# A graph-attention and FP4 feed-forward kernel: a fourth PSUM bank for one projection, with the weight quantiser's scales moved from PSUM to SBUF

**Trace summary.** One profiled execution on the slowest core, in us unless ns is written; L12 is line 12 of the kernel. 1 busy time (PEld: TensorE's weight loads), 2 busy tenths in 40 slices (PEclk: granted clock), 3 DMA queues, 4 the chain that ended last, 5 costly groups with the idle time before them and its releaser, 6 DMA issues.

```text
span 632.3 us, 8405 instructions
## 1 busy us (share of the span) xinstructions
PE 544.5 (86%) x2261; PEld 379.9 (60%) x2262; DVE 495.7 (78%) x929; ACT 214.3 (34%) x459; POOL 171.2 (27%) x188
## 2 busy tenths in 40 slices
PE   2999978888879888882699999678979999999996
PEld 1888756666656665551478888435545555555552
DVE  5775788899878985557687878789988999999833
ACT  1013544455444543320555555123231232221210
POOL 0000677677777777750000000000000000000000
PEclk9999999999999999995599999897979999999999
DMA  9992455555545443330000099900001110011112
GB/s 286 264 234 70 121 159 167 158 176 158 161 145 143 129 120 105 106 94 1 0 0 0 0 221 198 325 4 0 2 0 32 34 32 28 6 33 32 32 34 65
DMA packets 33548, 61.28 MB, mean 97 GB/s; under 512 B 5103, under 2 KB 22124, under 8 KB 33522
## 3 DMA queue, kind: packets, MB, share of 16 engines
q1 hardware_dynamic: 25554, 38.85, 22.7%
q0 software_dynamic: 7968, 22.11, 13.1%
HBM read 50.20 MB, written 10.75 MB: 96 GB/s over the span
## 4 chain that ended last, share of the span: by engine, by line
PE 48%; POOL 22%; DVE 13%; issue 8%; DMA 7%; ACT 1%; SPq 1%; ACTq 0%; DVEq 0%; POOLq 0%
POOL arena L490 22%; PE psum L1483 13%; PE psum L1547 10%; PE psum L1567 8%; PE psum L1277 6%; DMA arena<-xl_table,idx 6%; PE psum L1527 5%; PE psum L1293 1%; PE psum L1536 1%; PE psum L1492 1%; DVE arena L836 1%; DVE arena L845 1%; DVE arena L844 1%; DVE arena L846 1%; DVE q_max L833 1%
## 5 line engine op out<-in xcount | busy, mean ns | idle before, releaser
L490 POOL DMA_INDIRECT arena<-xl_table,idx x166 | 161.1, 971 | 64.4 <-issue 48.5
L1381 PE MATMUL psum<-arena,slide 128*128 (+1 forms) x332 | 103.2, 392 | 11.8 <-DMA arena<-xl_table,idx 10.9
L1376 PE MATMUL psum<-xr_all,onehotT 125*128 x332 | 102.0, 388 | 0.1
L1547 PE MATMUL psum<-arena 128*125 128x352 f32 x320 | 99.1, 469 | 2.1 <-ACT arena L681 2.1
L961 DVE SCALAR_TENSOR_TENSOR msg<-psum,att_row 128x512 f32<-128x512 f32 x83 | 57.0, 687 | 46.7 <-PE psum L1381 46.3
L1483 PE MATMUL psum<-arena,scratch 128*125 (+1 forms) x332 | 90.7, 412 | 2.8 <-DVE arena L1083 2.8
L1547 PEld LDWEIGHTS psum<-arena 128*125 128x125 f32 x320 | 61.2, 192 | 40.9 <-issue 7.2
L498 POOL TENSOR_TENSOR r_y<-r_a,r_half 125x1 f32<-125x1 f32 x10 | 5.8, 582 | 285.9 <-DVE r_a L1179 285.9
L1381 PEld LDWEIGHTS psum<-arena,slide 128*128 128x128 f32 x332 | 59.7, 191 | 33.4 <-issue 15.2
L568 ACT ACTIVATE scratch<-psum,part_no 125x256 f32<-125x256 f32 x83 | 39.0, 470 | 99.1 <-PE psum L1366 96.8
L1483 PEld LDWEIGHTS psum<-arena,scratch 128*125 128x125 f32 x332 | 58.0, 194 | 10.8 <-issue 4.5
(11 more groups left out here) (226 smaller groups left out, 681.2 us busy)
## 6 DMA issues: line engine op xcount, KB each, us to landing
arena<-xT SPq DMA_DIRECT2D x5, 1000.0 KB, 12.1
arena<-x SPq DMA_DIRECT2D x5, 896.0 KB
arena<-x SPq DMA_DIRECT2D x1, 4480.0 KB
out<-arena SPq DMA_DIRECT2D x10, 448.0 KB
arena<-gu_table SPq DMA_DIRECT2D x1, 2816.0 KB, 38.9
arena<-xl_table,idx POOLq DMA_INDIRECT x166, 2.8
arena<-f_gu SPq DMA_DIRECT2D x5, 512.0 KB, 5.1
gu_table<-arena SPq DMA_DIRECT2D x5, 512.0 KB, 3.7
```

The lines of the kernel that those rows point to most:

```text
L490: nc.gpsimd.indirect_dma_start(out=gathered[:, s, :], out_offset=None, in_=xl_table[:, :], in_offset=bass.IndirectOffsetOnAxis(ap=idx[:, s ...
L1376: mm(messages_at(g)[:, u * HID:(u + 1) * HID], onehotT[:, g % SLOTS, u, :], xr_all[0:BN, bass.ds(columns[u], HID)], start=True, stop=False)
L1381: last = mm(messages_at(g)[:, u * HID:(u + 1) * HID], ident, row_at(arena[:, :], at if i is None else i * (2 * SPAN * ROW * WORD) + at, HI ...
L1547: last = mm(bank[5 + half][0:BN, 0:INTER], xqT[:, k, :], gu_sb[:, k, half * INTER:(half + 1) * INTER], start=(k == 0), stop=(k == KC - 1))
```

**Timings so far.**

| what | value |
|---|---|
| median of three runs | 633.1 us |
| the profiled execution's own time | 634.13 us |
| its span in the trace | 632.3 us |
| PE busy | 544.5 us (86%) |
| VectorE (DVE) busy | 495.7 us (78%) |
| ScalarE (ACT) busy | 214.3 us (34%) |
| GpSimd (POOL) busy | 171.2 us (27%) |
| granted TensorE clock, mean | 0.953 |

**Computes.**

```python
# x (1250, 1024), src/dst (20000,) sorted by dst; HID = 256, H = 4 heads of D = 64
def _L0_gnn_ref(x, edge_index, rms_w, W_down, Wl, Wr, att, W_up):
    ms = jnp.mean(jnp.square(x), axis=-1, keepdims=True)
    x = x * jax.lax.rsqrt(ms + EPS) * rms_w
    x = x @ W_down
    loop = jnp.arange(n, dtype=edge_index.dtype)
    src = jnp.concatenate([edge_index[0], loop])
    dst = jnp.concatenate([edge_index[1], loop])
    xl = (x @ Wl).reshape(n, H, D)
    xr = (x @ Wr).reshape(n, H, D)
    msg = xl[src] + xr[dst]
    act = jnp.where(msg > 0, msg, NEG_SLOPE * msg)
    e = jnp.einsum('ehd,hd->eh', act, att)
    m = jax.ops.segment_max(e, dst, num_segments=n)
    p = jnp.exp(e - m[dst])
    denom = jax.ops.segment_sum(p, dst, num_segments=n)
    alpha = p / (denom[dst] + 1e-16)
    out = jax.ops.segment_sum(alpha[..., None] * xl[src], dst, num_segments=n)
    return out.reshape(n, HID) @ W_up

def fp4_quant_dequant(x):                  # blocks of 16
    scale = jnp.max(jnp.abs(xb), axis=-1, keepdims=True) / 6.0
    scale = jnp.maximum(scale, jnp.float32(1e-12))
    xn = xb / scale
    idx = jnp.searchsorted(_MID, jnp.abs(xn))
    q = _GRID[idx] * jnp.sign(xn) * scale
...
x = x + _L0_gnn_ref(_layernorm(x, axis=-1), edge_index, ...)
x = x + ffn(_layernorm(x, axis=-1))        # h = silu(gate) * up; down; all linears through FP4
```

**Modification.** The list of PSUM banks that `right_rows` goes through gets a fourth entry, bank 5, and its waits are shifted by one to fit. The scales and inverse scales of the weight quantiser, which were kept in bank 5, are now kept in the SBUF tensors `q_scale` and `q_max`; the inverse overwrites the maxima.

```diff
-XR_BANKS = (4, 2, 3)
+XR_BANKS = (4, 5, 2, 3)
...
-        wq_scale, wq_inverse = bank[5][:, 0:NQ], bank[5][:, NQ:2 * NQ]
...
-                nc.scalar.activation(xr_sb[:, b, :], bank[XR_BANKS[b % 3]][0:BN, 0:HID], ACT.Copy,
+                nc.scalar.activation(xr_sb[:, b, :], bank[XR_BANKS[b % 4]][0:BN, 0:HID], ACT.Copy,
...
-                most, scale = block_numbers(kind, q_max), block_numbers(kind, wq_scale)
+                most, scale = block_numbers(kind, q_max), block_numbers(kind, q_scale)
...
-                mark(nc.vector.reciprocal(block_numbers(kind, wq_inverse), scale))
+                mark(nc.vector.reciprocal(most, scale))
...
-                nc.vector.tensor_tensor(in_blocks(kind, q_v), in_blocks(kind, q_in), per_element(kind, wq_inverse),
+                nc.vector.tensor_tensor(in_blocks(kind, q_v), in_blocks(kind, q_in), per_element(kind, q_max),
...
-                                        per_element(kind, wq_scale),
+                                        per_element(kind, q_scale),
...
-                if b >= 3:
-                    pe.wait_ge(xr_ready, b - 2)
-                elif b >= 1:
-                    pe.wait_ge(xl_ready, NB - 2 + b)
+                if b >= 4:
+                    pe.wait_ge(xr_ready, b - 3)
+                elif b >= 2:
+                    pe.wait_ge(xl_ready, NB - 3 + b)
                 for half in range(2):
-                    last = mm(bank[XR_BANKS[b % 3]][0:BN, 0:HID], hT[:, half, b * BN:(b + 1) * BN], wr_sb[:, half, :],
+                    last = mm(bank[XR_BANKS[b % 4]][0:BN, 0:HID], hT[:, half, b * BN:(b + 1) * BN], wr_sb[:, half, :],
                               start=(half == 0), stop=(half == 1))
```

**Effect.** The kernel now needs 0.69% more time.

The changed kernel takes 637.99 us (median of five runs, 636.33 to 638.59) against 633.1 us; the ratio is 1.0069, with a 95% interval of 1.004 to 1.0098. The profiled execution took 638.2 us, with a span of 636.4 us against 632.3. The 22 executions of the changed kernel that are on record with this result lie between 634.47 and 640.77 us, with a median of 637.7 us.

What follows compares the result with a forecast made beforehand. The prediction took GpSimd's issues to bound the gather stage and the fourth bank to give about nothing. A 5.9 us GpSimd loss, cut to 5.1 and then 3.9 us, gave 637.0 us, range 633.0 to 641.0.

Steps and rivals of the forecast that it cites:

- The fourth PSUM bank is worth nothing: Right projection: TensorE runs eight blocks without a gap in 7.07 us, so a fourth bank gains about nothing.
- The gather stage is bound by GpSimd: Gather stage: 166 GpSimd issues take 161.1 us, about 139 us of it on the chain that ended last.
- Two-operand SBUF work of VectorE holds GpSimd back: Quantiser beside gathers: an issue takes 1.38 us beside two-operand SBUF operations, 0.95 us beside a multiplication with its scale in PSUM.
- The loss is 0.31 us for each us of such VectorE time, 5.9 us in all: Gather stage: 0.43 us lost per 1.38 us of two-operand SBUF work, over 18 operations, costs GpSimd 5.9 us.
- the row under it: Profile row in the gather stage: two SBUF operations of 0.69 us each beside an issue of 1.38 us, 0.43 us more.
- A third of the operations are on narrower tiles, some 19 us in all: Quantiser, nine tiles in the gather stage: 18 operations, a third on narrower tiles, some 19 us of VectorE time.
- The discounts: Gather stage: 5.9 us times 139/161 for the chain's share gives 5.1 us; waits for landings leave 3.9 us.
- VectorE's own durations hardly change: Quantiser on VectorE: its operations take nearly the same time after the change; no size given.
- The way to the other side: Gather start: long issue at 67 us not VectorE's doing, nothing lost, 632.8 us; chance of within 0.3% was 0.29.

**Why the prediction was right in direction and size, and which term was mis-sized.**

The main cause: the two wide multiplications of the weight quantiser, whose second operand was moved from PSUM to SBUF, hold up the gathers that GpSimd issues while they run, and the gather stage is bound by GpSimd. With everything of the change kept and only that operand read from PSUM again (two small copies per tile put it there), the kernel took 633.04 us beside 632.32 us for the kernel before, and its gathers were busy for 161.2 us; as changed, they are busy for 169.1 us and the kernel took 637.99 us beside 633.1 us.

- **The fourth PSUM bank is worth nothing.** Right. TensorE ran the first eight blocks of the right projection in 7.07 us with three banks and in 7.07 us with four, without a gap. With four banks, and the scales back in PSUM for the tiles of the gather stage, the kernel took 633.68 us beside 632.32 us. With three banks and both scales in SBUF it showed the whole loss, 640.72 us beside 632.32 us.
- **The gather stage is bound by GpSimd, so what its issues lose comes out at the end.** Right, with the discount that was made for it. Its 166 issues lost 8.0 us, 3.1 us of that disappeared in waits for landings, and the last gather started 5.1 us later; the kernel's median grew by 4.9 us. The discount is no constant: in another session, beside the kernel before, the same changed kernel lost 7.5 us, with 8.7 us lost by the issues in its trace.
- **Two-operand SBUF work of VectorE holds GpSimd back, and the same work with one operand in PSUM does not.** Right, on thin evidence: one gather that took 1.38 us in place of 0.95 us beside such operations, and one that took 0.95 us beside a multiplication with its scale in PSUM. After the change a gather issued 0.18 us into the dividing multiplication took 1.85 us, and over all eight traces each of the 49 gathers issued during such a multiplication with one operand in PSUM took 0.94 to 0.95 us.
- **The loss is 0.31 us for each us of such VectorE time, 5.9 us in all.** This term of the sum was mis-sized, its form was wrong, and the row under it was misread: the issues lost 8.0 us, 7.5 us of it behind the two multiplications. The price took two operations of 0.69 us together, as 1.38 us beside one gather that lost 0.43 us. But the first of them had ended at 67.16 us, before the gather started at 67.33. The second ran until 67.88, and the gather ended 0.83 us after it, at 68.71. So the row already showed a gather that waits for the end of one operation. GpSimd isn't slowed in proportion: how much a gather loses depends on how long the one operation still has to run, less 0.13 us. With a gather every 1.25 us (0.95 us and 0.30 us between), an operation of d us costs on average (d - 0.13) times (d - 0.13) / 2.5: 0.48 us at 1.22 us and 0.23 us at 0.89 us. For twelve of the one and six of the other that makes 7.1 us, an estimate from these rows; measured behind the multiplications were 7.5 us here, and 6.5 and 7.6 us in the two other traces with both scales in SBUF. Over some 20 us of VectorE time that is 0.33 to 0.38 us for each us. That the 0.31 lies near it is luck: the one operation that did hold the gather cost 0.43 us for 0.69 us. With each multiplication cut in halves, the same work in the same place, the issues lost 4.6 us instead of 8.7 us and the kernel took 635.82 us instead of 639.36 us. A proportional loss would not have moved.
- **A third of the operations are on narrower tiles, some 19 us in all.** Right as a count (eighteen operations, six of 0.89 us), but they sum to 19.9 us; this changed little.
- **The discounts.** The sum took 5.9 us down to 5.1 us for GpSimd's share of the chain, and to 3.9 us for waits that would hide some. The price was too low by 2.1 us, the discounts took off 2.0 us where 3.1 us disappeared on the way to the median, and so the total of 3.9 us lies 1.0 us under the measured 4.9 us. The errors partly offset each other, so the closeness of the total is in part luck; beside the 7.5 us of the other session the same 3.9 us would have been about half.
- **VectorE's own durations hardly change.** Right: on tiles of 128x1024 the two multiplications take 1.215 and 1.226 us on average after, and took 1.212 and 1.222 us before; on the narrower tiles they are 0.004 and 0.005 us longer.
- **The way to the other side: the long issue at 67 us belongs to the start of the gathers, and the small operations get shorter in SBUF.** It did not come about. In the kernel after, the gather next to the first (67.30) took 0.95 us, and the one at 69.81 took 1.42 us, beside the same operation with two SBUF operands as before (69.72, 0.69 us) and ending 0.82 us after it. The small operations did get shorter, the scale's from 0.22 to 0.19 us and the inverse's from 0.56 to 0.55 us (medians), some 0.4 us over nine tiles, and the kernel was slower all the same.

**What to carry to other kernels.**

When GpSimd issues indirect DMAs on the critical path, look at what VectorE runs beside it: an operation that reads both tensor operands from SBUF delays an issue until it ends, and moving one operand, even a small broadcast one, to PSUM takes the delay away at next to no cost to VectorE (0.03 us for the operation that makes the scale, 0.01 us for the inverse). If it must stay in SBUF, a long operation cut in two costs the issues about half (4.6 us instead of 8.7 us here). Price such an overlap by the length of one operation and not by the sum of them, and look in the timeline which operation was running when the issue started. Other operations may be doing the same already: in the kernel before 18 of the 165 gathers behind the first took over 1.00 us, in all 3.8 us more than their usual 0.95 us, and none of them was held by the two multiplications. And before a buffer is added to a rotation, look whether the producer ever waits for one: TensorE's eight blocks back to back said that it did not, and the place that was freed for the buffer was worth more where it was.

**What the runs showed of the hardware that was not expected.**

- The hold is exact, and what decides is which of the two started first. In the eight traces a gather (the first of each left aside) was issued 177 times while a VectorE operation of 0.5 us or more with both tensor operands in SBUF had been running for at least 0.014 us. In all cases but one it ended 0.82 us after that operation (within 0.025 us), or took its usual 0.95 us where the operation was in its last 0.13 us. Where the operation began at least 0.04 us after the gather, it left the gather alone. Two gathers of the kernel before, in the middle of an operation and level with its start:

```profile
90.56 0.68 DVE L885 TENSOR_TENSOR arena<-arena 128x1024 bf16<-128x1024 bf16 x1
90.81 1.25 POOL L490 DMA_INDIRECT arena<-xl_table,idx  x1 [0.30 <-issue]
...
106.46 0.73 DVE L885 TENSOR_TENSOR arena<-arena 128x1024 bf16<-128x1024 bf16 x1
106.47 0.95 POOL L490 DMA_INDIRECT arena<-xl_table,idx  x1 [0.30 <-issue]
```

- The other side hardly pays. Only where the two started level (the operation from 0.013 us before the gather to 0.009 us after it, twenty cases) did the gather take its usual 0.95 us and the operation 0.03 to 0.05 us more, as the 0.73 us above in place of 0.69. In the one exception among the 177 the gather also took 0.95 us, and the operation 0.06 us more. Elsewhere a gather under way cost VectorE nothing: the multiplications with both operands in SBUF were 3 to 5 ns longer on average in the kernel after than those with one in PSUM in the kernel before, at each width.
- Two tensor operands in SBUF are not the only trigger. The rounding's `TENSOR_SCALAR` operations on int32, which read one tensor from SBUF and write it there, held each of the 42 gathers issued in the middle of them, also in the kernel before:

```profile
152.56 0.41 DVE L880 TENSOR_SCALAR arena<-arena 128x512 int32<-128x512 int32 x1
152.70 1.09 POOL L490 DMA_INDIRECT arena<-xl_table,idx  x1 [0.30 <-issue]
```

- The reductions of 1.21 us and the multiplications of messages from PSUM did not hold a gather: those beside them took 0.95 us.
